# Norm 0 of the token mixer: six PSUM banks for its transposes, magnitudes first, CT copies behind

**Profile.** The page is one execution under the profiler, slowest core; times in us unless marked ns, Lnnn a source line. Parts: engine busy times, 40 slices in busy tenths (PEclk is TensorE's granted clock), DMA queues, the critical chain, the costliest instruction groups (busy, mean ns, idle before and its releaser), DMA issues.

```text
span 435.8 us, 5930 instructions
## 1 busy us (share of the span) xinstructions
PE 416.6 (96%) x2104; PEld 315.8 (72%) x2104; DVE 342.7 (79%) x594; ACT 217.1 (50%) x524; POOL 134.8 (31%) x146
## 2 busy tenths in 40 slices
PE   5999999999999999998999999999999998999996
PEld 5876997677766899997756666666666696677763
DVE  5885957565566899997999999999999788554553
ACT  2646076677743999572123322232223368577660
POOL 5609610255540000002133233322332501155550
PEclk9999977999999999999999999999999999999999
DMA  8400023000002000003667788777977505000001
GB/s 260 129 2 1 2 51 60 0 2 0 0 2 97 2 0 2 0 2 59 110 125 134 137 162 144 132 129 136 179 129 129 106 0 111 0 2 18 26 18 48
DMA packets 14415, 28.79 MB, mean 66 GB/s; under 512 B 1892, under 2 KB 6959, under 8 KB 14071
## 3 DMA queue, kind: packets, MB, share of 16 engines
q0 software_dynamic: 7776, 22.02, 27.8%
q1 hardware_dynamic: 6092, 6.24, 4.7%
q10 hardware_dynamic: 522, 0.21, 0.2%
HBM read 5.26 MB, written 1.18 MB: 15 GB/s over the span
## 4 chain that ended last, share of the span: by engine, by line
PE 80%; DVE 9%; ACT 6%; issue 2%; DMA 1%; POOL 1%; ACTq 0%; DVEq 0%
PE B L1194 24%; PE B L1151 10%; PE B L970 8%; PE B L973 6%; PE B L975 5%; PE B L974 5%; PE B L1041 4%; PE B L1019 3%; DVE prod L918 3%; PE B L1202 2%; PE B L1201 2%; PE B L1087 2%; PE B L1001 2%; PE B L985 2%; ACT hg L449 1%
## 5 line engine op out<-in xcount | busy, mean ns | idle before, releaser
L1194 PE MATMUL B<-prod,ident 128*128 128x384 f32 x240 | 84.7, 491 | 2.0 <-DVE prod L918 1.8
L367 POOL DMA_DIRECT2D prod<-prod x40 | 33.9, 848 | 149.4 <-DVE prod L918 141.5
L309 POOL TENSOR_TENSOR hlo<-hs,hhi 128x460 fp32r<-128x460 f32 (+1 forms) x44 | 52.3, 1190 | 73.5 <-ACT hhi L455 73.5
L730 DVE TENSOR_TENSOR hs<-hg,B 128x460 f32<-128x460 f32 (+1 forms) x80 | 49.1, 631 | 26.6 <-PE B L1019 26.4
L449 ACT ACTIVATE hg<-B,b 128x460 f32<-128x460 f32 (+1 forms) x80 | 51.4, 645 | 35.1 <-PE B L975 29.0
L1194 PEld LDWEIGHTS B<-prod,ident 128*128 128x128 f32 x240 | 43.9, 189 | 32.5 <-DVE prod L918 8.2
L970 PE MATMUL B<-ident 128*128 128x128 f32 x384 | 51.2, 287 | 4.6 <-DMA ident<-ident_in 4.6
L1151 PE MATMUL B<-fstack,taps 128*128 128x384 f32 x288 | 52.9, 344 | 0.0
L1151 PEld LDWEIGHTS B<-fstack,taps 128*128 128x128 f32 x288 | 52.0, 188 | 0.0
L970 PEld LDWEIGHTS B<-ident 128*128 128x128 f32 x384 | 47.8, 200 | 4.9 <-DMA ident<-ident_in 4.6
L918 DVE TENSOR_TENSOR prod<-hA,stepc 128x2304 f32<-128x2304 f32 (+1 forms) x20 | 42.5, 2155 | 4.8 <-issue 3.8
(11 more groups left out here) (189 smaller groups left out, 774.6 us busy)
## 6 DMA issues: line engine op xcount, KB each, us to landing
prod<-prod POOLq DMA_DIRECT2D x40, 384.0 KB, 4.2
XN<-XN POOLq DMA_DIRECT2D x10, 384.0 KB, 4.5
X<-XN POOLq DMA_DIRECT2D x4, 576.0 KB, 6.5
wraw<-w_in SPq DMA_DIRECT2D x2, 1024.0 KB, 8.5
X<-x_in SPq DMA_DIRECT2D x6, 192.0 KB, 4.2
dft<-dft_in SPq DMA_DIRECT2D x1, 850.5 KB
out<-X SPq DMA_DIRECT2D x3, 256.0 KB, 2.3
syn<-syn_in SPq DMA_DIRECT2D x1, 567.0 KB
```

The lines of the kernel that those rows point to most:

```text
L309: nc.gpsimd.tensor_tensor(hlo[:, u % 4, 0:w], hs[:, u % 4, 0:w], hhi[:, u % 4, 0:w].bitcast(f32), SUB).then_inc(m["lo_pool"], 1)
L730: tt(hs[:, u % 4, 0:w], hg[:, u % AHEAD, 0:w], sbank(u)[:, 0:w], MUL).then_inc(m["hs_ready"], 1)
L1194: ins = mmul(B[g][:, 0:GN], ident[:, :], pslot(c, k)[:, h:h + GN], start=False, stop=last)
```

**Timings so far.**

| | before |
|---|---|
| median of 3 runs | 434.96 us |
| profiled execution | 437.64 us |
| its span | 435.8 us |
| TensorE matmuls busy (PE) | 416.6 us, 96% |
| VectorE busy (DVE) | 342.7 us, 79% |
| ScalarE busy (ACT) | 217.1 us, 50% |
| chain that ended last | PE 80%, DVE 9%, ACT 6% |

**Computes.**

```python
x = x + _L0_conv_ref(_ln_c(x), ...)      # norm 0 over the channels, then:
    a = jnp.abs(x)
    mn = a.min(axis=(1, 2), keepdims=True)
    ptp = a.max(axis=(1, 2), keepdims=True) - mn
    q = jnp.floor(255.0 * (a - mn) / ptp)
    f = jnp.fft.fftshift(jnp.fft.fft2(q), axes=(-2, -1))   # only 2x2 frequencies are kept
    ...
    fuse_Value = _conv1x1(fuse, Wv, bv)
```

**Change tried.** Norm 0 uses the six banks 0 to 5, one for each group, so that no transpose waits for a copy. ScalarE's part of the loop is then the magnitudes alone, with a semaphore of their own (abs_ready) that VectorE's reductions wait for; the six CT copies come behind the loop, and TensorE waits for all of them before it writes those banks again. In groups 1, 3 and 5 ScalarE makes two of the three normalized tiles and VectorE one. The fillers ahead of norm 0's transposes are 24 instead of 32.

```diff
--- before.py
+++ after.py
@@ -166,6 +166,7 @@
                                                   sem("ln_act"))
         tr_done, ct_ready, chi_ready, clo_ready = sem("tr_done"), sem("ct_ready"), sem("chi_ready"), sem("clo_ready")
         v_done = sem("v_done")
+        abs_ready = sem("abs_ready")
         q_ready = sem("q_ready")
         qtr_done, qT_ready = sem("qtr_done"), sem("qT_ready")
         coef_done, coef_ready = sem("coef_done"), sem("coef_ready")
@@ -255,6 +256,9 @@
         def sbank(u):
             return B[(6, 7, 3)[u % 3]]
 
+        def dve_tiles(li, g):
+            return GT - 2 if li == 0 and g % 2 else GT - 1
+
         VBANK = (0, 1, 4, 5, 7, 6)
         OBANK = (6, 7, 0, 1, 2, 3)
 
@@ -398,21 +402,21 @@
                 nc.scalar.activation(warm[:, len(loads):len(loads) + 1], warm[:, 0:1], func)
 
             def norm_last(li, g):
-                t = GT * g + GT - 1
-                nc.scalar.activation(XN[:, t, :], X[:, t, :], ACT.Identity, bias=lnt[:, 8, t:t + 1],
-                                     scale=lnt[:, 7, t:t + 1]).then_inc(ln_act, 1)
+                for t in range(GT * g + dve_tiles(li, g), GT * (g + 1)):
+                    last = nc.scalar.activation(XN[:, t, :], X[:, t, :], ACT.Identity, bias=lnt[:, 8, t:t + 1],
+                                                scale=lnt[:, 7, t:t + 1])
+                last.then_inc(ln_act, 1)
 
             def evac_ct(li, g):
                 act.wait_ge(tr_done, G * li + g + 1)
-                b, src = g % 2, B[g % 2][:, 0:GN]
+                b, src = g % 2, B[g if li == 0 else g % 2][:, 0:GN]
                 if li == 2:
                     rows = slice(1 + GR * g, 1 + GR * (g + 1))
                     for h in range(2):
                         nc.scalar.copy(fstack[h][half(h), rows, 1:1 + W], bimg(b)[half(h)])
                     nc.scalar.copy(fpad[:, rows, 1:1 + W], bimg(b)).then_inc(ct_ready, 1)
                 elif li == 0:
-                    nc.scalar.activation(absx[:, gcol(g)], src, ACT.Abs)
-                    nc.scalar.copy(CT[:, gcol(g)], src).then_inc(ct_ready, 1)
+                    nc.scalar.activation(absx[:, gcol(g)], src, ACT.Abs).then_inc(abs_ready, 1)
                 else:
                     nc.scalar.copy(CT[:, gcol(g)], src).then_inc(ct_ready, 1)
                     nc.scalar.copy(chi[:, gcol(g)], src).then_inc(chi_ready, 1)
@@ -488,6 +492,8 @@
             nc.scalar.copy(identr[:, :], ident[:, :]).then_inc(identr_ready, 1)
             std(0)
             to_ch(0)
+            for g in range(G):
+                nc.scalar.copy(CT[:, gcol(g)], B[g][:, 0:GN]).then_inc(ct_ready, 1)
             for g in range(G):
                 act.wait_ge(qtr_done, g + 1)
                 nc.scalar.copy(quantT[:, gcol(g)], B[g % 2][:, :].bitcast(bf16)[:, 0:GN]).then_inc(qT_ready, 1)
@@ -638,7 +644,7 @@
                 link(nc.vector.reciprocal(lnt[:, 7, :], lnt[:, 5, :]))
                 stt(lnt[:, 8, :], lnt[:, 0, :], -0.5, lnt[:, 7, :], MUL, MUL).then_inc(ln_fac, 1)
                 for g in range(G):
-                    for t in range(GT * g, GT * (g + 1) - 1):
+                    for t in range(GT * g, GT * g + dve_tiles(li, g)):
                         last = ts(XN[:, t, :], X[:, t, :], lnt[:, 6, t:t + 1], lnt[:, 7, t:t + 1], SUB, MUL)
                     last.then_inc(ln_dve, 1)
 
@@ -771,7 +777,7 @@
             norm(0, 1e-6)
 
             for g in range(G):
-                dve.wait_ge(ct_ready, g + 1)
+                dve.wait_ge(abs_ready, g + 1)
                 nc.vector.tensor_reduce(mnx[:, 0, g:g + 1], absx[:, gcol(g)], AX.X, ALU.min)
                 last = nc.vector.tensor_reduce(mnx[:, 1, g:g + 1], absx[:, gcol(g)], AX.X, ALU.max)
             link(last)
@@ -975,14 +981,14 @@
                 return mmul(out, alo, bhi, start=False, stop=stop)
 
             def group_to_ch(li, g):
-                if g >= 2:
+                if li and g >= 2:
                     pe.wait_ge(ct_ready, G * li + g - 1)
                     if li in (1, 3):
                         pe.wait_ge(chi_ready, G * (li // 2) + g - 1)
                 pe.wait_ge(ln_dve, G * li + g + 1)
                 pe.wait_ge(ln_act, G * li + g + 1)
                 for k in range(GT):
-                    last = tr(btile(g % 2, k), XN[:, GT * g + k, :], ident[:, :])
+                    last = tr(btile(g % 2 if li else g, k), XN[:, GT * g + k, :], ident[:, :])
                 last.then_inc(tr_done, 1)
 
             def to_ch(li):
@@ -1088,11 +1094,12 @@
                 return last
 
             pe.wait_ge(ld_id, 16)
-            keep_warm(32)
+            keep_warm(24)
             to_ch(0)
             pe.wait_ge(ld_a, 16 * 3)
             pe.wait_ge(ld_syn, 16 * 2)
             keep_warm(20)
+            pe.wait_ge(ct_ready, G)
             for g in range(G + 1):
                 if g < G:
                     if g >= 2:
```

**After the run.** Change in run time: -0.52%.

The changed kernel takes 431.91 us (median of 7 runs, 431.52 to 436.11), the kernel before 434.91 us (7 runs beside it); the ratio is 0.9948, with an interval of 0.9923 to 0.9973. Timed once more with 12 runs beside 22 of the kernel before, the ratio was 0.9964 (0.9928 to 0.9999). In some executions of either kernel TensorE runs at half clock for ten microseconds or more, which adds 3 to 13 us, so medians of the executions with a mean granted clock of at least 0.996 stand beside: in that second timing 432.22 us (6 executions) against 434.69 us (18). The gain is then about 2.5 us. It is the gain of these executions: over all executions of that second timing the means are 435.52 us for the changed kernel and 435.32 us for the kernel before, since 6 of 12 against 4 of 22 had a lower clock.

The account below looks back on a forecast made before the run. The opening was taken as bound by TensorE's queue of fillers, then by ScalarE. Last transposes 2.65 us earlier shift everything behind: 434.96 - 2.6 gives 432.4 us, 8 times in 10 between 430.9 and 433.8.

Parts of the forecast that it names:

- The fillers ahead of norm 0's transposes hold the opening: Opening, TensorE's queue: eight fillers fewer are 16 records, 1.8 us, so the first transposes start near 11.8 us.
- ScalarE's loop gets shorter: Norm 0's loop: ten ScalarE operations of 0.39 us, 3.9 us, lead to the last tile; last transposes near 16.3, not 18.98.
- VectorE doesn't bind: Opening: VectorE's first quantized group, ending at 23.81 us, 0.45 us before TensorE takes it, moves about 2.9 us earlier.
- The clock as the risk: TensorE's half-clock stretch around 60 to 64 us could grow by about 6 us of work, cost 3 us more: 435.4 us.
- Six CT copies under the fillers: Moved behind ScalarE's loop, the six copies, about 2.2 us, end near 20 us, under the fillers.

**Why the prediction held, and which step did not.**

The main cause is the one forecast: the opening got shorter, mostly by the eight fillers fewer (2.1 us by themselves) and then by ScalarE's shorter loop (0.9 us by itself), and what lies behind it changed little. The synthesis matmuls, the first work behind the opening, begin 1.8 to 2.7 us earlier. From their start to the end of the span the kernel before takes 401.2 us (433.1 - 31.94, in an execution at full clock), the changed kernel 400.6 us (430.6 - 30.00) and, in another execution, 400.3 us (429.5 - 29.25); what the last 0.6 to 0.9 us are, no run here tells. Forecast were 432.4 us and a gain of 2.6; measured are 431.91 us at first and 432.22 us in the undisturbed executions of a second timing, a gain of about 2.5. That the sum comes so close is in part luck: the fillers' time alone varies by 1.25 us between executions, and a term that was put at nothing, VectorE, binds in some of them.

- **The fillers ahead of norm 0's transposes hold the opening: right, the largest term.** Forecast 1.8 us for eight fillers, 16 records. With 24 instead of 32 fillers in the kernel before and nothing else changed, the time fell from 434.67 to 432.61 us, 2.1 us, and the loop behind moved as it was (5.34 us in both). The fillers ended at 11.33 to 12.72 us in five profiled executions with 24 and at 13.78 to 13.97 us in three with 32, 1.8 us apart in the mean.
- **ScalarE's loop gets shorter: right, and of the size.** Forecast was 4.5 us from the first transposes to the last instead of 5.34; with the loop changed and all 32 fillers kept it took 4.65, and the kernel 433.79 us, 0.9 us less. The term is a count of ScalarE operations at the spacing that the trace shows, 0.38 to 0.39 us for a tile and 0.38 to 0.43 for a magnitude. The Trainium skill ("ScalarE: Activation LUTs", What ACT_TABLE_LOAD costs) gives 186 ns plus 0.833 ns for each element of a row, 93 ns more for each scale or bias that is read from memory, and an overlap of 93 ns back to back; an estimate from it for a tile of 128 elements with both is 0.39 us, and the trace agrees with 0.38 to 0.39.
- **"VectorE doesn't bind": this step failed, in one of two profiled executions of the changed kernel.** The prediction let VectorE's first quantized group come 2.9 us earlier, by its numbers 0.7 us ahead of TensorE. In one execution it came 2.05 us earlier, and still 0.7 us ahead (21.76 against 22.48 us). In the other VectorE was the chain that ended last: twelve reductions of 0.46 us without a gap, and TensorE waiting 0.24 us for the second quantized group. The prediction looked at when the last magnitude is ready, and not at VectorE's own chain, nine tiles of 2.3 us in all and twelve reductions of 5.5, that starts with the landing of X. A group's two reductions take 0.92 us; the old loop brought a group every 1.07 us (5.34 over five), the new one every 0.93 (4.65 over five), so VectorE has next to nothing left to catch up with. Nor did the prediction look at GpSimd: in that execution two scalings and a quantization of VectorE took 0.6 us longer than in the kernel before, while GpSimd ran beside them. By these numbers TensorE would not have waited without the 0.6 us; no run tested it. The statistics of X ended at 9.07 and 9.20 us in two executions of the changed kernel; in the kernel before they ended at 8.74 and 9.31 us in two, which changed nothing there, as the fillers ran on to 13.6 us and later. The two parts, 2.1 and 0.9 us alone, make 2.5 us together; the missing 0.5 us fits this limit, but is no larger than the scatter of the executions (1.3 us over six of the changed kernel), so the loss is not shown by the times. Giving VectorE its three tiles back shows the same limit: the last transposes came at 15.42 us, TensorE then waited 1.33 us for VectorE, and the time, in another timing beside the changed kernel, stayed (432.30 against 432.22 us).
- **The clock as the risk: the wrong picture, and the risk came at another place.** The prediction took the half-clock stretch around 60 us as a part of the kernel, worth 5 us, that might grow or shrink. By the mean clock of 0.984 to 0.988 it is in 8 of 75 executions of kernels with 32 fillers and in 4 of 50 with 24. It costs about 3 us in the kernel before (437.71 to 438.15 us where the undisturbed median is 434.69) and about 4 in the changed kernel (435.96 to 436.54 where it is 432.22). A longer stretch, in both profiled cases ahead of that place, cost 7 to 13 us in 10 of the 50 executions with 24 fillers and, by its clock of 0.975, in one of the 75 with 32; the prediction had no term for one at another place.
- **Six CT copies under the fillers: right.** They take 2.39 us from 18.16 us on and end before 20.6 us; TensorE's fillers run until 22.65 us, so its wait for all copies costs nothing.

**What to carry to other kernels.**

Fillers that keep TensorE busy ahead of real work are in its queue: when the work behind them gets ready earlier than they end, they are the critical path, and a row of fillers that nothing releases but their own count should be sized by when its successor is ready. Look at the clocks of many executions before and after, though: here the kernels with fewer fillers ran at half clock in a later stage more often. When two limits lie one behind the other, shortening both can uncover the third, so sums of parts should be checked against the engine that was last hidden, here VectorE with the input load ahead of it, and against what that engine will now run beside. Read a clock dip in one profiled execution as one execution until the clocks of several runs show it.

**What the runs showed of the hardware.**

**Fillers at the start take a varying time.** The same 48 filler records took 6.96, 7.09, 7.67, 8.17 and 8.21 us in five profiled executions of kernels with 24 fillers: each begins at about half the rate (in the kernel before 16 records in the 3.4 us from 4.6 us on, 0.21 us each) and reaches 0.11 us at a different moment. The Trainium skill ("TensorE: Matmul & The Clock Gate", What you observe) puts the scatter of the moment at which back-to-back matmuls turn fast at 500 ns either way from run to run; the trace shows a larger scatter. The 1.25 us between the shortest and the longest of the five are, at 0.10 us lost by each slow record, some 12 slow records of 0.21 us, or an estimated 2.6 us between the earliest and the latest such moment. The column of the granted clock reads 1.00 all through the opening, also where a record takes 0.21 us; the rate of the records has to be read beside it.

**A half-clock stretch at another place.** Of the 50 executions of kernels with 24 fillers, 10 had a mean clock of 0.960 to 0.977 and took 440.5 to 446.0 us; of the 75 with 32 fillers one did (0.975, 442.17 us). In the two of them that were profiled TensorE ran at half clock through the query and value projections. The windows of the kernel before with 24 fillers ahead of norm 0 and nothing else changed, with the columns of the earlier trace rows (stretch, its length, busy time and records of PE, PEld, DVE, ACT and POOL, granted clock, DMA share, GB/s):

```profile
34.00:50.00 16.00, 16.00 (x55) 10.25 (x55) 7.57 (x17) 4.90 (x12) 9.79 (x10) 0.50 0.00 1
```

and of the kernel before, where the same 16 us hold nearly twice the matmuls at a clock of 1.00:

```profile
34.00:50.00 16.00, 15.51 (x102) 11.37 (x101) 12.04 (x29) 6.09 (x14) 14.66 (x14) 1.00 0.01 2
```

The chip of the day does not explain it, as the kernels were timed side by side: on one chip 3 of 19 executions with 24 fillers had it and 1 of 53 with 32, on another 7 of 24 and 0 of 22; in the first timing of the changed kernel it was none of 7. The changed loop with 32 fillers had it in 0 of 12, so it seems to go with the fewer fillers and not with the loop. Whether the fillers themselves or the earlier arrival of these stages makes it more frequent is open; no run here was made to tell that, and the gain above is that of the executions without it.

**VectorE's scalings are longer beside GpSimd.** The two scalings of 128x384 elements ahead of the first quantized group took 0.87 us in three profiled executions in which GpSimd's small operations were over, 1.21 to 1.29 us in four in which one of 0.71 to 0.72 us fell onto them, and 0.95 us in one in which such an operation ended 0.24 us after the first scaling began and the next, of 0.42 us, met the second. The reductions kept their spacing of 0.46 to 0.47 us beside such operations. That GpSimd is the cause is argued from these overlaps; no run moved its work.
